# Two PSUM banks for each batch parity, an earlier second attention and the fourth norm on ScalarE in a two-layer gated cross-attention kernel

**Profile.** How to read it: one execution, slowest core, us unless ns; L and a number is a source line. 1 busy time by engine, 2 the same in 40 slices (tenths; PEclk the granted TensorE clock), 3 DMA queues, 4 the chain that set the end, 5 groups by cost and what they waited for, 6 DMA issues and landing times.

```text
span 197.8 us, 2981 instructions; the slowest of 8 cores (195.0 to 197.8 us)
## 1 busy us (share of the span) xinstructions
PE 172.8 (87%) x1128; PEld 145.3 (73%) x1132; DVE 133.9 (68%) x269; ACT 103.8 (52%) x177; POOL 53.6 (27%) x49
## 2 busy tenths in 40 slices
PE   0329999999999999999999999999999959769670
PEld 0128888888888888999899999999998844334230
DVE  1187497667682557764473738567994789999974
ACT  4176426366453442964564433773775666576530
POOL 2010014510502001530220000046034236778490
PEclk9999999999999999999999999999999996999999
DMA  5897992863352123499899875459700000020035
GB/s 132 284 326 240 369 303 102 207 225 106 106 122 95 20 86 109 40 218 227 249 160 226 205 272 200 122 113 142 174 0 0 3 2 0 0 95 15 0 119 200
DMA packets 12446, 27.76 MB, mean 140 GB/s; under 512 B 1680, under 2 KB 4752, under 8 KB 12432
## 3 DMA queue, kind: packets, MB, share of 16 engines
q1 hardware_dynamic: 9824, 24.43, 38.8%
q0 software_dynamic: 2608, 3.15, 11.8%
HBM read 28.62 MB, written 2.10 MB: 155 GB/s over the span
## 4 chain that ended last, share of the span: by engine, by line
PE 69%; DVE 13%; DMA 10%; ACT 5%; issue 1%; POOL 1%; SPq 0%; DVEq 0%; ACTq 0%; POOLq 0%
PE kg L606 14%; PE kg L607 13%; PE kg L608 13%; DMA w_raw<-in_w_chunks_dram 6%; DMA xs<-in_x_dram 4%; PE double L614 3%; PE single L667 3%; PE double L708 3%; PE single L634 3%; PE double L750 3%; DVE sm L960 3%; PE single L614 2%; PE double L776 1%; PE double L646 1%; PE double L648 1%; PE double L647 1%
## 5 line engine op out<-in xcount | busy, mean ns | idle before, releaser
L798 DVE TENSOR_TENSOR w_parts<-w_raw,w_parts 128x1024 fp32r<-128x1024 f32 x23 | 28.1, 1221 | 15.4 <-ACT w_parts L468 15.4
L606 PE MATMUL kg<-kT_parts,w_parts 128*128 128x256 f32 x128 | 37.8, 295 | 0.0
L608 PE MATMUL kg<-kT_parts,w_parts 128*128 128x256 f32 x128 | 36.2, 283 | 0.0
L607 PE MATMUL kg<-kT_parts,w_parts 128*128 128x256 f32 x128 | 36.2, 283 | 0.0
L606 PE MATMUL kg<-ctxT_parts,w_parts 128*128 128x512 f32 x64 | 27.1, 423 | 8.0 <-DVE ctxT_parts L809 8.0
L468 ACT ACTIVATE w_parts<-w_raw 128x1024 fp32r<-128x1024 f32 x23 | 24.3, 1058 | 18.2 <-PE kg L608 15.7
L386 POOL TENSOR_TENSOR rstd<-var_eps,minus_half 128x1 f32<-128x1 f32 x16 | 9.5, 597 | 87.6 <-DVE var_eps L861 61.7
L607 PE MATMUL kg<-ctxT_parts,w_parts 128*128 128x512 f32 x64 | 25.6, 400 | 0.0
L608 PE MATMUL kg<-ctxT_parts,w_parts 128*128 128x512 f32 x64 | 25.5, 399 | 0.0
L606 PEld LDWEIGHTS kg<-kT_parts,w_parts 128*128 128x128 f32 x128 | 24.6, 192 | 0.5 <-DVE w_parts L798 0.2
L607 PEld LDWEIGHTS kg<-kT_parts,w_parts 128*128 128x128 f32 x128 | 24.5, 191 | 0.2
(11 more groups left out here) (192 smaller groups left out, 348.2 us busy)
## 6 DMA issues: line engine op xcount, KB each, us to landing
w_raw<-in_w_chunks_dram SPq DMA_DIRECT2D x23, 512.0 KB, 6.1
ctxT_raw<-in_ctx_T_dram SPq DMA_DIRECT2D x8, 256.0 KB, 9.1
xs<-in_x_dram SPq DMA_DIRECT2D x4, 512.0 KB, 11.6
ctx_raw<-in_ctx_dram SPq DMA_DIRECT2D x4, 512.0 KB, 8.5
out_dram<-xs SPq DMA_DIRECT2D x8, 256.0 KB, 2.2
wuT<-in_w_up_T_dram POOLq DMA_DIRECT2D x1, 1024.0 KB, 15.1
wdT<-in_w_down_T_dram POOLq DMA_DIRECT2D x1, 1024.0 KB, 11.7
ctx_raw<-in_w_gate_T_dram POOLq DMA_DIRECT2D x1, 1024.0 KB, 13.8
```

The costliest lines, as they stand in the source:

```text
L606: nc.tensor.matmul(bank, w_hi[:, i % 2, k, :], of_hi, start=(k == 0), stop=False)
L607: nc.tensor.matmul(bank, w_hi[:, i % 2, k, :], of_lo, start=False, stop=False)
L608: ins = nc.tensor.matmul(bank, w_lo[:, i % 2, k, :], of_hi, start=False, stop=(k == KD - 1))
L798: nc.vector.tensor_tensor(w_lo[:, i % 2, :, :].rearrange("p k m -> p (k m)"), w_raw[:, i % RAW, :], w_hi[:, i % 2, :, :].rearrange("p k m ...
```

**Old kernel.**

| | us |
|---|---|
| time, median of 3 runs (lowest, highest) | 201.61 (200.38, 202.08) |
| profiled execution, its own time | 199.91 |
| its span on the slowest core (all cores) | 197.8 (195.0 to 197.8) |
| TensorE busy | 172.8 (87%) |
| VectorE busy | 133.9 (68%) |
| ScalarE busy | 103.8 (52%) |
| GpSimd busy | 53.6 (27%) |

**Computes.**

```python
# x, ctx: 32 batches of 128 x 1024, float32
x = x + tanh(g_xattn[0]) * softmax(LN(x) @ ctx.T) @ ctx                       # first attention
n = LN(x); s = 8 * softmax(n @ Wr.T + br)                                     # adapter: 8 experts of rank 16
x = x + tanh(g_ffn[0]) * 2 * sum_h s[h] * (n @ A[h].T) @ B[h].T
Q = LN(x) @ Wq.T + bq; K = ctx @ Wk.T + bk                                    # second attention
x = x + tanh(g_xattn[1]) * softmax(Q @ K.T / 32) @ ctx
n = bf16(LN(x))                                                               # FFN on integer codes, 1024 -> 512 -> 1024
g = qgemm(quant(n * inv_gate), w_gate); u = qgemm(quant(n * inv_up), w_up)
x = x + tanh(g_ffn[1]) * qgemm(quant(clip(silu(g) * u) * inv_inter), w_down)
```

**Patch.** The order of every engine is rewritten. In PSUM the first three stages of a batch now use only the two banks of `double` of its parity; the FFN uses `single`, `kg`, `double0` and `double1` for batches 0 to 3. The turns, scores and attention products of the second attention of batches 0 and 1 now stand ahead of the adapter of batches 2 and 3; the third turn of batch 3 and the FFN's code turns of batch 0 now stand behind the last unit. At the start `x` of batch 0 is loaded first, TensorE runs 12 matmuls of ones, and a unit of chunk 0 waits for its high parts and its low parts one after the other. The fourth norm moves from VectorE to ScalarE, as do the small operations for the means; those for the variances move to GpSimd. The factor of the scores goes into the copy of `gT` and the last gate into a weight row, so two small VectorE operations of each batch fall away.

```diff
@@ -24,53 +24,51 @@
 
 SCHEDULE = {
     "tensor": """
-project.0 turn1.0 project.1-5 scores0.0 project.6-11 turn_probs0.0 project.12-19 turn1.1 project.20-22 pv0.0 scores0.1
-project.23-29 turn2.0 project.30 low.0 project.31-37 turn_low.0 project.38 turn_probs0.1 project.39 lora.0 project.40
-pv0.1 turn1.2 project.41-47 scores0.2 project.48-51 turn2.1 turn_probs0.2 project.52-55 low.1 project.56-58 turn_low.1
-project.59-62 lora.1 project.63-66 turn1.3 pv0.2 project.67-68 scores0.3 project.69-76 turn2.2 project.77-87 low.2
-project.88-93 turn_low.2 project.94 turn_probs0.3 project.95 lora.2 pv0.3 project.96-112 turn2.3 project.113-114 low.3
-project.115-120 turn_low.3 project.121-125 turn3.0 project.126 lora.3 project.127-137 scores1.0 turn3.1 project.138
-turn_probs1.0 project.139-146 pv1.0 turn3.2 project.147-154 scores1.1 project.155-160 turn_probs1.1 project.161-165
-turn3.3 project.166-167 pv1.1 project.168-175 turn_u.0 project.176-185 turn_g.0 project.186-191 gate.0 scores1.2 up.0
-turn_probs1.2 scores1.3 pv1.2 turn_u.1 turn_probs1.3 turn_g.1 pv1.3 turn_inter.0 gate.1 down.0 up.1 turn_g.2 turn_u.2
-gate.2 turn_g.3 up.2 turn_u.3 gate.3 up.3 turn_inter.1 down.1 turn_inter.2 down.2 turn_inter.3 down.3
+project.0 turn1.0 project.1-4 scores0.0 project.5-6 turn_probs0.0 turn1.1 project.7 scores0.1 project.8-12
+turn_probs0.1 project.13 pv0.0 project.14-25 turn2.0 project.26 pv0.1 project.27-31 low.0 project.32-46 turn_low.0
+project.47 turn2.1 project.48-51 lora.0 project.52-61 turn1.2 project.62-65 low.1 project.66-71 scores0.2
+project.72-73 turn_low.1 project.74-76 lora.1 project.77-87 turn1.3 project.88-89 turn_probs0.2 project.90-99
+scores0.3 project.100-106 turn_probs0.3 project.107-110 pv0.2 project.111-113 pv0.3 project.114-126 turn3.0-1
+project.127-135 scores1.0-1 project.136 turn_probs1.0 project.137-138 turn_probs1.1 project.139-141 pv1.0
+project.142-150 turn2.2 project.151 pv1.1 project.152-154 low.2 project.155-157 turn2.3 project.158-159 low.3
+project.160-164 turn_low.2 project.165-171 turn_low.3 project.172-173 lora.2 project.174-178 lora.3 project.179-189
+turn3.2 project.190-191 turn_g.0 turn_u.0 scores1.2 gate.0 turn_probs1.2 turn3.3 pv1.2 up.0 scores1.3 turn_probs1.3
+turn_g.1 turn_u.1 pv1.3 turn_inter.0 down.0 turn_u.2 gate.1 turn_g.2 gate.2 up.1-2 turn_g.3 turn_u.3 gate.3 up.3
+turn_inter.1 down.1 turn_inter.2 down.2 turn_inter.3 down.3
     "vector": """
-ctxT.0 stats1.0 norm1.0 ctxT.1-7 weights.1 scores0.0 small.0 project.7 weights.2 stats1.1 turn_probs0.0 norm1.1
-stats1.2 project.15 weights.3 pv0.0 stats1.3 mean2.0 var2.0 norm2.0 project.23 weights.4 low.0 scores0.1 split_up.0
-route.0 norm1.2 weights.5 project.31 turn_low.0 turn_probs0.1 lora.0 weights.6 pv0.1 mean2.1 mean3.0 project.39 var2.1
-norm2.1 scores0.2 var3.0 project.47 weights.7 low.1 route.1 weights.8 norm1.3 turn_probs0.2 turn_low.1 project.55
-lora.1 mean3.1 weights.9 project.63 pv0.2 mean2.2 var2.2 norm2.2 weights.10 norm3.0 weights.11 scores0.3 weights.12
-low.2 var3.1 route.2 turn_low.2 turn_probs0.3 lora.2 mean3.2 pv0.3 mean2.3 weights.13 var3.2 var2.3 weights.14 norm2.3
-weights.15 low.3 route.3 turn_low.3 norm3.1 weights.16-17 lora.3 weights.18 mean3.3 scores1.0 norm3.2 halve.0
-turn_probs1.0 weights.19 pv1.0 var3.3 mean4.0 norm3.3 var4.0 weights.20 scores1.1 norm4.0 codes.0 turn_probs1.1
-scale_u.0 weights.21 pv1.1 mean4.1 weights.22 var4.1 scale_g.0 weights.23 norm4.1 codes.1 scale_u.1 gate.0 scores1.2
-scale_g.1 turn_probs1.2 silu.0 scores1.3 pv1.2 mean4.2 scale_i.0 var4.2 turn_probs1.3 norm4.2 codes.2 pv1.3 mean4.3
-scale_u.2 var4.3 gate.1 norm4.3 scale_g.2 down.0 codes.3 scale_g.3 scale_u.3 gate.2 silu.1-2 gate.3 scale_i.1-2 silu.3
-down.1 scale_i.3 down.2-3
+stats1.0 ctxT.0 norm1.0 ctxT.1-4 stats1.1 ctxT.5-6 scores0.0 norm1.1 ctxT.7 weights.1 stats1.2 small.0 scores0.1
+turn_probs0.0 project.7 weights.2 pv0.0 turn_probs0.1 project.15 weights.3 norm2.0 stats1.3 project.23 split_up.0
+weights.4 pv0.1 norm1.2 low.0 weights.5 route.0 project.31 weights.6 norm2.1 project.39 turn_low.0 project.47 lora.0
+weights.7-8 project.55 project.63 weights.9 low.1 route.1 norm1.3 turn_low.1 weights.10 scores0.2 norm3.0 lora.1
+weights.11-13 scores0.3 turn_probs0.2-3 weights.14 pv0.2 weights.15 norm3.1 pv0.3 weights.16 halve.0-1 weights.17
+norm2.2-3 scores1.0-1 turn_probs1.0 weights.18 pv1.0 turn_probs1.1 weights.19 codes.0 pv1.1 scale_u.0 low.2 weights.20
+scale_g.0 weights.21 route.2 codes.1 low.3 turn_low.2 route.3 weights.22 lora.2 turn_low.3 weights.23 scale_g.1 lora.3
+norm3.2 scale_u.1 norm3.3 scores1.2 turn_probs1.2 gate.0 pv1.2 silu.0 scores1.3 scale_i.0 turn_probs1.3 codes.2 pv1.3
+scale_u.2 down.0 scale_g.2 codes.3 scale_u.3 gate.1-2 scale_g.3 silu.1-2 scale_i.1 gate.3 scale_i.2 silu.3 down.1
+scale_i.3 down.2-3
...
     "sync": """
-first.0 ctxT.0 x.0 first.1 ctxT.1-6 w.1 ctxT.7 w.2 x.1 bias.0 small.0 ii.0 ctx.0 x.2 ctx.1 w.3 x.3 w.4-5 ctx.2 down.0
-up.0 w.6-9 ctx.3 w.10-13 row.0 w.14-17 row.1-2 w.18-19 row.3 w.20 row.4 w.21-23 store.0-7
+x.0 first.0 ctxT.0-1 first.1 ctxT.2-4 x.1 ctxT.5-7 w.1 bias.0 x.2 small.0 ctx.0-1 w.2 ii.0 w.3 down.0 x.3 up.0 w.4
+ctx.2-3 w.5-14 row.0 w.15-17 row.1-2 w.18 row.3-4 w.19-23 store.0-7
 """}
...
-        att_bank = [double[0], double[0], double[0], kg]
-
-
-        ffn_bank = [[double[1][:, h, :] for h in range(NH)], [single[h][:, :] for h in range(NH)],
-                    [double[1][:, h, :] for h in range(NH)], [double[0][:, h, :] for h in range(NH)]]
+        att_bank = [double[b % 2] for b in range(NB)]
+
+
+        ffn_bank = [[single[h][:, :] for h in range(NH)], [kg[:, h, :] for h in range(NH)],
+                    [double[0][:, h, :] for h in range(NH)], [double[1][:, h, :] for h in range(NH)]]
...
-                pool.wait_ge(ln_var[n].sem, ln_var[n].at(b))
-                nc.gpsimd.tensor_tensor(rstd[:, b, n:n + 1], var_eps[:, b, n:n + 1], minus_half[:, :],
-                                        ALU.pow).then_inc(ln_rstd[n].sem, 1)
+                if n == 0:
+                    pool.wait_ge(ln_var.sem, ln_var.at(b))
+                else:
+                    pool.wait_ge(squares_done[n].sem, squares_done[n].at(b))
+                    eps_added[0] += 1
+                    nc.gpsimd.tensor_scalar(var_eps[:, b, n:n + 1], sq_sum[:, b, n:n + 1], 1.0 / D, LN_EPS, ALU.mult, ALU.add).then_inc(pool_chain, 1)
+                    pool.wait_ge(pool_chain, eps_added[0])
+                ins = nc.gpsimd.tensor_tensor(rstd[:, b, n:n + 1], var_eps[:, b, n:n + 1], minus_half[:, :], ALU.pow)
+                if n < 3:
+                    ins.then_inc(ln_rstd[n].sem, 1)
+                else:
+                    eps_added[0] += 1
+                    ins.then_inc(pool_chain, 1)
+                    pool.wait_ge(pool_chain, eps_added[0])
+                    nc.gpsimd.tensor_tensor(shift4[:, b:b + 1], neg_mean[:, b, n:n + 1], rstd[:, b, n:n + 1], ALU.mult).then_inc(ln_rstd[n].sem, 1)
...
-            def squares(n):
+            means = [0]
+
+            def squares(n, added):
                 def square(b):
-                    act.wait_ge(mean_done[n].sem, mean_done[n].at(b))
+                    act.wait_ge(added.sem, added.at(b))
+                    means[0] += 1
+                    nc.scalar.activation(neg_mean[:, b, n:n + 1], x_sum[:, b, n:n + 1], ACT.Copy, scale=-1.0 / D).then_inc(act_chain, 1)
+                    act.wait_ge(act_chain, means[0])
...
+            def norm4(b):
+                if b == 0:
+
+                    act.wait_ge(chunk_done.sem, chunk_done.at(2 * KD - 1))
+                elif b == 1:
+
+                    act.wait_ge(pv[1].sem, pv[1].at(1))
+                elif b == 2:
+
+                    act.wait_ge(chunk_done.sem, chunk_done.at(CHUNKS - 1))
+                act.wait_ge(ln_rstd[3].sem, ln_rstd[3].at(b))
+                nc.scalar.activation(xb[b], xs[:, b, :], ACT.Identity, bias=shift4[:, b:b + 1], scale=rstd[:, b, 3:4]).then_inc(xb_ready.sem, 1)
...
+            pe.wait_ge(ones_ready, 1)
+            for _ in range(WARM):
+
+                nc.tensor.matmul(double[1][:, 1, 0:P], ones[:, :], ones[:, :], start=True, stop=True)
...
-                    pe.wait_ge(w0_lo, k // 4 + 1)
+                    pe.wait_ge(w0_hi, k // 4 + 1)
...
-                if i <= 1:
-                    pe.wait_ge(ctxT_lo_done.sem, ctxT_lo_done.at(k))
+                if i == 0:
+                    pe.wait_ge(ctxT_hi_done.sem, ctxT_hi_done.at(k))
...
                 nc.tensor.matmul(bank, w_hi[:, i % 2, k, :], of_hi, start=(k == 0), stop=False)
+                if i == 0:
+                    pe.wait_ge(ctxT_lo_done.sem, ctxT_lo_done.at(k))
                 nc.tensor.matmul(bank, w_hi[:, i % 2, k, :], of_lo, start=False, stop=False)
+                if i == 0 and k % 4 == 0:
+                    pe.wait_ge(w0_lo, k // 4 + 1)
                 ins = nc.tensor.matmul(bank, w_lo[:, i % 2, k, :], of_hi, start=False, stop=(k == KD - 1))
...
             def turn3(b):
```

(130 more changed lines are left out.)

26 lines of the change are left out of this document (5 added, 21 removed).

**After the run.** Run time went up by 6.3%.

The changed kernel takes 213.72 us (median of 4 runs, 211.49 to 214.51) against 201.77 us before: ratio 1.0629, 95% interval 1.0568 to 1.069. It is slower by 12 us; 195.3 us was forecast.

What follows compares the result with a forecast made beforehand. TensorE was taken to bound the kernel from about 13 us until the last projection, VectorE behind it. Savings of 4 + 1.8 - 1.5 + 2 = 6.3 us turn 201.6 into 195.3 us, range 191 to 200.

Steps and rivals of the forecast that it cites:

- the 1.5 us charged for new waits among TensorE's steps: Middle: closer dependent steps, such as both scores, both transposes and the adapter of batches 2 and 3, cost 1.5 us.
- VectorE's saving: Behind the last projection: VectorE, busy 4.90 of 5 us, loses norms of 0.82 us and some small operations.
- The head: Start: x loaded first lands near 5 us, norm and turn follow some 4 us earlier; 4 us saved, VectorE's extra work included.
- The step that the warming would add up to 2 us: Start: warming matmuls raise TensorE's clock early, worth up to 2 us, contained in the 4 us of the start.
- matmuls of 0.43 us: Start: projection matmuls cost 0.43 us at the low clock until 17.4 us and 0.23 behind it.
- The middle: TensorE's full stretch: transposes moved out save 1.8 us, new waits between closer dependent steps cost 1.5 us.
- A stall of 10 us in the adapter and the weight splits: Middle: tightened orders, each engine strictly in sequence, stall TensorE by 10 us, giving 205 us; slower had chance 0.07.
- The turns: Full stretch: a third turn (0.87 us) and two code turns (0.46 each) move to TensorE's later idle slots, saving 1.8 us.
- The tail: Behind the last projection: VectorE's relief saves 2 us, though batch 3's norm ends later and the last attention product starts no earlier.

**Why the prediction was wrong.**

**The main cause: VectorE waits in line for two rows.** The forecast was 195.3 us and the time 213.7. The step that failed first is the 1.5 us charged for new waits among TensorE's steps: a single wait, for loads that the forecast left out, stopped TensorE for 9.5 us. The new order of VectorE asks for two weight rows, which only the FFN's end needs, between the splits of chunks 16 and 17. On the slowest core the rows were issued at 99.8 and 100.3 us, VectorE came to them at 103.6, and they landed 16.4 and 20.1 us after their issue. VectorE stood 12.5 and 3.7 us, TensorE 9.53 us, and TensorE's granted clock, behind this standstill, was 0.50 of full speed, the lower of its two levels (1.2 of 2.4 GHz), from 120 to 125 us and 0.71 from 125 to 130. With these two operations, the scalings of the rows, 1.2 us in all, moved behind the last chunk's split, and nothing else changed, the kernel took 205.2 us: 8.5 of the 12 us (by the ratios to the kernel before, 1.024 against 1.0629, 7.8 us). The metric is the slowest core, so one core with slow transfers sets it: in the profiled run the core that waited least had a span of 199.5 us, the one that waited most 211.3.

**Why they landed late.** The change delays the first of five rows to the end of a later step, and on every core the load queue, which works in order, stood 7.2 us for it while the DMA engines had little to do (share 0.21 on the slowest core); a chunk that could have gone 5 us earlier stood behind it. Then all five rows, 2 MB, go out within 9.2 us where they were spread over 32 us, among chunks that TensorE needs. With the two rows issued right behind the first instead, the kernel took 209.7 us: now a chunk came late, ScalarE waited 10.2 us for it and TensorE stopped for 6.08 us. So the stretch behind the first row is short of transfers, and what saved time was to let wait only what isn't needed yet. With the two operations late, the slowest core still stopped 2.2 us for a chunk. The chunks ahead of the rows in the queue weren't tried.

**The second cause: two engines released at once.** The prediction knew that the fourth norm moves to ScalarE and counted VectorE's saving. It did not see what the norm's place had fixed: VectorE began its codes (the products that are rounded for the FFN) ahead of GpSimd, which does the same on the same input. Now, for batch 2, whose codes stand on the path behind the last unit, GpSimd begins first and VectorE's take 3.20 instead of 1.23 us. With GpSimd held back until VectorE's codes are done, on top of the late scalings, the kernel took 201.5 us, 3.7 us less; 2.1 us of that are in the stretch behind the last unit. Of the rest, about 1 us is by the traces again a small VectorE operation beside GpSimd's codes, 2.10 us with them and 0.29 without.

The Trainium skill, page "SBUF — State Buffer", section "Who interferes with whom", says that a VectorE instruction with two inputs in SBUF contends with a GpSimd instruction that reads SBUF, and that issue order decides which of the two is blocked. The trace agrees: GpSimd's 2.14 us end at 176.61, and VectorE's codes end 1.09 us behind that, near their 1.23 us alone.

**The head: right in kind, too large.** I counted 4 us for the earlier x and the warmed clock. x did land near 5 us as forecast (10.0 before, 4.4 now on the slowest core), but the first turn (a transpose on TensorE) came only 1.5 us earlier in the mean of the cores, 10.6 against 12.1 us: the norm ahead of it stands in VectorE's list behind splits that wait for ScalarE. The first scores end at 17.8 against 20.3 us in the mean; with the one projection unit (0.7 us) less that is done by then, that is 1.8 us. Between the slowest cores it is 3.2 us (17.6 against 21.5), and 1.4 us for the kernel with both causes out, that is, with the late scalings and GpSimd held back (19.4). TensorE's first real matmul still waits for the first piece of ctxT until 8.3 to 9.8 us. The step that the warming would add up to 2 us to this was wrong: without it the kernel with late scalings took 205.4 us, with it 205.2. The warming ends about 3 us too early; it shortens the first real matmul on half of the cores, but the matmuls of the next unit are slow again on these. The forecast called the matmuls of 0.43 us those of the low clock; the recorded clock of that stretch was 1.00, so this was read from the durations alone.

**The middle: the step that failed.** I charged 1.5 us for new waits among TensorE's neighbouring steps. With both causes out the small ones sum to 2.5 us (0.64, 0.46, 0.95 and 0.43 on the slowest core), 1 us more than charged. A stall of 10 us in the adapter and the weight splits, which I named as the way to the other side, did come in size, 9.53 us, and at a weight split, but neither from the adapter nor from too much work for VectorE, which stood idle meanwhile: I had read the orders for work and banks, and not for what each step waits for among the loads.

**The turns: out of the full stretch, but not off the path.** I let 1.8 us of transposes (turns) leave the full stretch for idle slots behind it. They left, but the last stretch grew.

**The tail: wrong sign.** I forecast 2 us less. From the last copy of gT to the end it was 47.3 us before (150.47 to 197.8), 51.0 in the changed kernel (160.34 to 211.3), and 49.4 with both causes out (149.69 to 199.1), each on the slowest core; the means of the cores are 47.5, 50.4 and 48.4. VectorE's relief did not shorten it. With both causes out, the chain of waits goes through the norm of batch 2, whose small operations now wait in GpSimd's list and whose last step is ScalarE's: 5.7 us from x to the codes against 3.3 before. How the tail's other lengthening divides between the turns and VectorE's new order wasn't tried.

For the kernel with both causes out the spans of the slowest cores then nearly add up: -1.4 (head) -1.8 (turns, as forecast; not measured by itself) +2.5 (small waits) +2.1 (tail) = +1.4 us, and 199.1 - 197.8 = 1.3. What the change gains at the front it gives back behind; its time was 201.5 us, ratio 1.0043 (0.9991 to 1.0095), the same as before.

**What to carry to other kernels.**

Where engines run their lists in order, read a new order for what each step waits for, loads above all: here an operation of 0.4 us that nobody needed for 50 us stopped everything behind it because its data were late. The load queue is such a list as well: a load that waits holds back the loads behind it, and then they go out in a bunch. Before an operation moves to another engine, ask which engines its end releases, and in what order the two then start. A warm-up that ended about 3 us ahead of the real work gained nothing measurable here; one that runs into the work wasn't tried.

**What the runs showed of the hardware.**

Two operations that each read two inputs did not run side by side where VectorE and GpSimd overlapped: with GpSimd first, GpSimd took 2.14 and VectorE 3.20 us; with VectorE first, VectorE took 1.23 and GpSimd 3.18; one after the other they took 1.22 and 2.14. One after the other both were done 3.5 us after the start (163.84 to 167.34), against 3.2 us overlapped, so here VectorE could go first at a cost of 0.3 us for the pair.

A full DMA share did not mean a steady rate: 144 GB/s at a share of 1.05 from 105 to 110 us, while rows and a weight were under way, and 303 GB/s at 1.04 from 20 to 25 us. And the same row landed after 6.2 us on one core and 16.4 us on another. What sets these rates wasn't tried.
